# A selective-scan and expert kernel: first loads split, first batch's u by Silu, step bias folded into its matmul, experts' rounded halves copied on ScalarE

### What is the reference?

```python
x = x + ssm(ctx, z=layernorm(x))           # 4 batches, state of 16 per channel
    xc = causal_conv4(in_proj_w @ ctx);  u = silu(xc + conv_b)
    dt_lo, Bm, Cm = split(x_proj_w @ u)    # 8, 16, 16 rows
    delta = softplus(dt_proj_w @ dt_lo + dt_proj_b)
    state = state * exp(delta * A) + (delta * u) * Bm;  y = sum(state * Cm)
    y = (y + D * u) * silu(z)
x = x + experts(layernorm(x))              # 8 experts of 256x256, top 2, RMS norm
x = x + attention(layernorm(x), ctx)
x = x + low_rank_mixture(layernorm(x))
```

### What does the change do?

- The first load is cut in two (the convolution's weights, then the rest), and batch 0's ctx gets a load of its own, ahead of the other three batches'.
- u of batch 0 comes from two Silu activations; batches 1 to 3 keep tanh, half and product.
- The projection's rows are reordered (B, C, step) and a row of ones is added below; the step's matmul reads all 41 rows, with zeros for B and C and the bias as the last weight row. So Abs is one instruction without bias, and the separate Relu pass goes: delta takes max(., 0) straight from PSUM.
- z of batch 0 is transposed into bank pA. xc of the next batch then waits for delta, and for the gate as before.
- The copies that make ew_hi move from VectorE to ScalarE.
- The lists of all engines are reordered.

```diff
-            sp.dma_start(early_sb[:, :], early).then_inc(early_in, 16)
-            sp.dma_start(ctx[:, :, DC - 1:], ctxT).then_inc(ctx_in, 16)
+            sp.dma_start(early_sb[:, 0:FIRST], early[:, 0:FIRST]).then_inc(first_in, 16)
+            sp.dma_start(ctx[:, 0, DC - 1:], ctxT[:, 0]).then_inc(ctx0_in, 16)
+            sp.dma_start(early_sb[:, FIRST:], early[:, FIRST:]).then_inc(early_in, 16)
             sp.dma_start(dtp[:, :], dt_projT).then_inc(dtp_in, 16)
+            sp.dma_start(ctx[:, 1:, DC - 1:], ctxT[:, 1:]).then_inc(ctx_in, 16)
...
+                    if b == 0:
+                        for h in range(H):
+                            i = fn(u[:, h], halves(pP[:, :])[:, h], ACT.Silu, bias=cst["conv_b"][:, h:h + 1])
+                        i.then_inc(first_u_done, 1)
+                        return
...
-                    for h in range(H):
-                        i = fn(sp_abs[:, h], halves(pP[:, :])[:, h], ACT.Abs, bias=cst["dt_b"][:, h:h + 1])
-                    i.then_inc(sp_abs_done.sem, 1)
-                if (b := at("sp_pos")) is not None:
-                    wait(act, dt_mm, b)
-                    wait(act, delta_done, b - 1)
-                    wait(act, u_done, b)
-                    for h in range(H):
-                        i = fn(sp_pos[:, h], halves(pP[:, :])[:, h], ACT.Relu, bias=cst["dt_b"][:, h:h + 1])
-                    i.then_inc(sp_pos_done.sem, 1)
+                    fn(sp_abs[:, :, :], halves(pP[:, :]), ACT.Abs).then_inc(sp_abs_done.sem, 1)
...
+                        fn(expert_piece(ew_hi_r, k), expert_piece(ew_raw, k), ACT.Copy).then_inc(experts_hi, 1)
...
-                    v.tensor_tensor(delta[:, b % 2], sp_pos[:, :, :], sp_log[:, :, :], ALU.add).then_inc(delta_done.sem, 1)
+                    v.scalar_tensor_tensor(delta[:, b % 2], halves(pP[:, :]), 0.0, sp_log[:, :, :], ALU.max, ALU.add).then_inc(delta_done.sem, 1)
...
-                        v.tensor_copy(expert_piece(ew_hi_r, k), expert_piece(ew_raw, k)).then_inc(experts_hi, 1)
...
+                    wait(pe, delta_done, b - 1)
                     wait(pe, gate_done, b - 1)
...
-                        i = mm(halves(pP[:, :])[:, h], dtp[:, h * P:(h + 1) * P], dtBC[0:DR, :], True, True)
+                        i = mm(halves(pP[:, :])[:, h], dtp[:, h * P:(h + 1) * P], dtBC[:, :], True, True)
...
-                    transposes(pP[:, :], zn).then_inc(zT_done.sem, 1)
+                    transposes(bank_z(b)[:, :], zn).then_inc(zT_done.sem, 1)
```

More of the change, by code:

```diff
@@ L36 @@
 DS, DC, DR = 16, 4, 8
+BCD = 2 * DS + DR
 E = 8
@@ L50 @@
 A_LEAST, RESTART = 1e-30, 1e33
-EARLY = [("in_projT", D), ("conv_w", DC * D), ("conv_b", H), ("x_projT", H * (DR + 2 * DS)), ("dt_b", H),
+FIRST = D + DC * D + H
+EARLY = [("in_projT", D), ("conv_w", DC * D), ("conv_b", H), ("x_projT", H * (DR + 2 * DS)),
          ("Dskip", H), ("A_log", H * DS), ("ident", P)]
@@ L63 @@
     "sp": {
-        "x": ((0,),), "BC_rows": ((1, 6, 13, 17),),
-        "BC": ((2, 8, 14, 19), (4, 9, 15, 20), (5, 11, 16, 21), (7, 12, 18, 22)), "late": ((3,),),
-        "eb_rows": ((10,),), "store": ((23, 24, 25, 26, 27, 28, 29, 30),),
+        "x": ((0,),), "BC_rows": ((1, 7, 13, 18),),
+        "BC": ((2, 8, 14, 19), (3, 9, 15, 20), (4, 10, 16, 22), (6, 11, 17, 23)), "late": ((5,),),
+        "eb_rows": ((12,),), "store": ((21, 24, 25, 26, 27, 28, 29, 30),),
     },
     "pool": {
-        "g_rstd": ((0, 1, 19, 27),), "du": ((2, 16, 45, 76),),
@@ L70 @@
-        "dBu": ((3, 21, 50, 81), (4, 22, 51, 83), (5, 23, 52, 87), (6, 26, 56, 89), (7, 28, 59, 90), (8, 29, 60, 94),
[4 rows of a table removed]
-        "esum": ((38, 57, 75, 92, 109, 122, 132, 140), (40, 58, 78, 95, 111, 124, 133, 141)),
-        "ynw": ((46, 64, 88, 105, 119, 129, 135, 144),), "yrms": ((47, 65, 91, 106, 118, 131, 137, 145),),
-        "a_rstd": ((54, 73, 98, 110, 125, 134, 139, 146),), "b_rstd": ((61, 85, 108, 117, 130, 138, 143, 147),),
+        "g_rstd": ((0, 6, 20, 28),), "du": ((1, 14, 44, 80),),
@@ L78 @@
+        "dBu": ((2, 21, 49, 82), (3, 22, 51, 83), (4, 23, 53, 87), (5, 25, 55, 89), (7, 26, 58, 95), (8, 29, 61, 97),
[4 rows of a table added]
+        "esum": ((37, 56, 75, 91, 108, 121, 131, 140), (39, 57, 76, 94, 111, 123, 133, 141)),
+        "yrms": ((47, 64, 85, 106, 118, 130, 138, 144),), "ynw": ((50, 65, 84, 104, 120, 128, 139, 143),),
+        "a_rstd": ((52, 70, 92, 110, 127, 135, 142, 146),), "b_rstd": ((59, 78, 96, 117, 134, 137, 145, 147),),
     },
     "act": {
-        "uth": ((0, 12, 37, 81),), "dtBC": ((1, 15, 43, 86),), "sp_abs": ((2, 17, 46, 91),),
@@ L81 @@
-        "sp_pos": ((3, 19, 48, 89),), "sp_exp": ((4, 23, 49, 98),), "zn": ((5, 9, 40, 79),),
-        "sp_log": ((6, 27, 66, 102),), "zth": ((7, 20, 50, 97),),
[3 rows of a table removed]
[L86 to L94, removed]
+        "uth": ((0, 21, 44, 89),), "dtBC": ((1, 24, 48, 92),),
@@ new lines @@
+        "experts_hi": ((2,), (3,), (4,), (7,), (9,), (16,), (17,), (23,)), "sp_abs": ((5, 27, 50, 98),),
+        "sp_exp": ((6, 28, 52, 101),), "sp_log": ((8, 30, 55, 106),),
[4 rows of a table added]
+        "aexp": ((37, 77, 129, 170),), "att": ((39, 80, 132, 178),), "attT": ((41, 82, 144, 189),),
+        "xn1": ((51, 67, 96, 120, 146, 166, 190, 194),), "xh": ((53, 69, 102, 124, 148, 173, 193, 204),),
+        "gth": ((57, 76, 108, 135, 155, 177, 196, 207),),
+        "silu": ((59, 79, 112, 137, 157, 181, 199, 208), (60, 84, 114, 139, 158, 185, 200, 209), (64, 85, 118, 142,
+            162, 186, 201, 217), (65, 91, 121, 143, 168, 188, 202, 218)),
@@ L95 @@
+        "combT": ((72, 97, 125, 150, 172, 192, 210, 220),), "yss": ((78, 104, 133, 159, 180, 197, 216, 223),),
+        "xn2T": ((88, 111, 138, 164, 195, 203, 222, 225),), "xn3": ((95, 127, 151, 182, 205, 211, 226, 229),),
+        "xn3T": ((99, 131, 163, 183, 206, 213, 227, 230),), "h1": ((103, 134, 167, 187, 212, 215, 228, 232),),
+        "alpha": ((109, 145, 171, 191, 214, 219, 231, 234),), "avxT": ((117, 153, 175, 198, 221, 224, 233, 235),),
     },
     "dve": {
-        "u": ((0, 27, 66, 127),), "experts_hi": ((1,), (3,), (4,), (5,), (6,), (9,), (16,), (17,)),
@@ L98 @@
-        "experts_lo": ((2,), (7,), (10,), (12,), (13,), (14,), (23,), (28,)), "g_stats": ((8, 11, 19, 61),),
-        "delta": ((15, 47, 103, 155),), "gate": ((18, 37, 83, 151),),
-        "scan": ((20, 59, 121, 195), (22, 64, 125, 199), (24, 69, 131, 203), (29, 72, 133, 208), (31, 75, 142, 209),
[6 rows of a table removed]
-            120, 191, 277)), "split_small": ((43,),), "amax": ((44, 105, 177, 256),), "arec": ((51, 111, 184, 260),),
-        "gated": ((62, 123, 197, 280),), "m_stats": ((65, 70, 126, 136, 204, 224, 283, 285),),
@@ L109 @@
-        "m_mv": ((67, 85, 129, 140, 207, 228, 284, 287),), "xl": ((73, 100, 143, 182, 217, 263, 290, 311),),
-        "logit": ((76, 104, 148, 187, 221, 267, 291, 313),), "top": ((78, 106, 150, 189, 223, 268, 293, 315),),
-        "gap": ((80, 107, 153, 192, 226, 269, 294, 316),), "topf": ((82, 109, 159, 194, 229, 274, 298, 318),),
[3 rows of a table removed]
-        "a_stats": ((116, 160, 215, 247, 282, 306, 325, 341),), "a_mv": ((117, 163, 218, 249, 286, 309, 326, 342),),
-        "x3": ((135, 173, 227, 253, 292, 314, 335, 344),), "b_stats": ((137, 190, 233, 255, 295, 317, 336, 345),),
@@ L117 @@
-        "b_mv": ((141, 196, 240, 265, 296, 323, 338, 346),), "lg2": ((158, 211, 257, 297, 321, 330, 347, 351),),
-        "lmax": ((162, 222, 259, 299, 322, 332, 348, 352),), "avx": ((170, 232, 262, 303, 328, 333, 350, 353),),
-        "lrec": ((174, 230, 272, 302, 327, 337, 349, 355),), "xout": ((193, 250, 278, 308, 334, 343, 354, 356),),
+        "experts_lo": ((0,), (1,), (3,), (4,), (25,), (28,), (37,), (48,)), "g_stats": ((2, 6, 17, 62),),
+        "delta": ((5, 31, 69, 148),),
+        "scan": ((7, 50, 113, 187), (9, 52, 117, 192), (11, 57, 120, 201), (14, 61, 123, 202), (15, 64, 131, 213),
[6 rows of a table added]
+            183, 269)), "gate": ((13, 34, 83, 164),), "later_u": ((20, 56, 122),), "amax": ((41, 98, 177, 245),),
@@ new lines @@
+        "arec": ((44, 103, 181, 255),), "split_small": ((51,),), "gated": ((53, 114, 188, 271),),
+        "m_stats": ((58, 73, 126, 132, 199, 219, 274, 279),), "m_mv": ((60, 80, 129, 150, 203, 227, 276, 283),),
+        "xl": ((65, 92, 137, 174, 212, 250, 284, 302),), "logit": ((68, 95, 141, 182, 215, 253, 287, 304),),
+        "top": ((70, 97, 143, 184, 218, 254, 288, 306),), "gap": ((72, 99, 146, 186, 221, 256, 289, 307),),
+        "topf": ((74, 101, 149, 190, 222, 258, 290, 308),),
[3 rows of a table added]
+        "a_stats": ((111, 151, 194, 236, 280, 293, 322, 332),), "a_mv": ((112, 156, 200, 240, 281, 297, 323, 333),),
@@ L120 @@
+        "x3": ((121, 161, 208, 246, 294, 303, 328, 335),), "b_stats": ((124, 163, 209, 260, 298, 305, 330, 336),),
+        "b_mv": ((127, 168, 210, 261, 300, 310, 331, 337),), "lg2": ((139, 196, 241, 275, 311, 317, 338, 341),),
```

(96 more changed lines are left out.)

### What does the profiler show before the change?

The page is one execution under the profiler, slowest core; times in us unless marked ns, Lnnn a source line. Parts: engine busy times, 40 slices in busy tenths (PEclk is TensorE's granted clock), DMA queues, the critical chain, the costliest instruction groups (busy, mean ns, idle before and its releaser), DMA issues. The chain is left out here.

```text
span 258.7 us, 4024 instructions
## 1 busy us (share of the span) xinstructions
PE 223.5 (86%) x1132; PEld 170.6 (66%) x1132; DVE 203.4 (79%) x396; ACT 186.5 (72%) x438; POOL 168.7 (65%) x236
## 2 busy tenths in 40 slices
PE   8682967649679898999999989999999999989884
PEld 5451744438457676858767876887877869777562
DVE  2188879999999999999999999999996354445422
ACT  2239367875689999999999799599569485674340
POOL 3016825578598898899789799888767554380400
PEclk9955577777988999999999999999999999999999
DMA  7939819472049000049720000000000000000001
GB/s 258 403 124 367 340 38 291 168 206 121 0 111 345 39 1 3 1 104 340 312 64 0 21 3 1 0 4 20 1 0 23 0 0 24 0 3 20 23 0 41
DMA packets 7526, 24.70 MB, mean 95 GB/s; under 512 B 1224, under 2 KB 2896, under 8 KB 7120
## 3 DMA queue, kind: packets, MB, share of 16 engines
q1 hardware_dynamic: 7504, 24.44, 26.9%
HBM read 23.24 MB, written 1.18 MB: 94 GB/s over the span
## 5 line engine op out<-in xcount | busy, mean ns | idle before, releaser
L460 POOL TENSOR_TENSOR dBu<-du,Brep 128x512 f32<-128x512 f32 x64 | 82.4, 1296 | 19.1 <-DVE dA L806 18.9
L806 DVE TENSOR_TENSOR_SCAN dA<-dA,dBu 128x512 f32<-128x512 f32 x64 | 77.2, 1217 | 0.7 <-POOL dBu L460 0.2
L615 ACT ACTIVATE dA<-delta,negA_n 128x256 f32<-128x256 f32 x128 | 55.0, 466 | 10.6 <-DVE hC L819 10.2
L997 PE MATMUL yT<-early_sb,hC 128*128 128x128 f32 x256 | 40.7, 292 | 6.7 <-DVE hC L819 6.4
L819 DVE TENSOR_TENSOR hC<-dA,Crep 128x512 f32<-128x512 f32 x64 | 42.8, 678 | 3.2 <-PE yT L997 2.6
L997 PEld LDWEIGHTS yT<-early_sb,hC 128*128 128x128 f32 x256 | 31.0, 149 | 16.1 <-DVE hC L819 11.8
L629 ACT ACTIVATE ew_raw<-ew_raw,whalf 128x256 f32<-128x256 f32 x64 | 35.0, 594 | 4.5 <-POOL whalf L496 3.5
L746 DVE TENSOR_TENSOR ew_raw<-hE,ew_raw 128x512 f32<-128x512 f32 x32 | 21.6, 679 | 11.0 <-ACT ew_raw L629 10.9
L916 PE MATMUL hE<-ew_hi,xh 128*128 128x512 f32 x64 | 28.8, 450 | 1.0 <-DVE ew_raw L746 0.7
L916 PE MATMUL hE<-ew_lo,xh 128*128 128x512 f32 x64 | 25.5, 398 | 0.0
L916 PE MATMUL hE<-ew_hi,xl 128*128 128x512 f32 x64 | 25.4, 398 | 0.0
(11 more groups left out here) (179 smaller groups left out, 471.5 us busy)
## 6 DMA issues: line engine op xcount, KB each, us to landing
Brep<-BC_rows SPq DMA_DIRECT2D x16, 512.0 KB, 7.1
Crep<-BC_rows SPq DMA_DIRECT2D x16, 512.0 KB, 8.0
ew_raw<-experts SPq DMA_DIRECT2D x1, 2048.0 KB, 9.7
late_sb<-late SPq DMA_DIRECT2D x1, 1950.0 KB, 9.9
xin<-x SPq DMA_DIRECT2D x1, 1024.0 KB, 11.7
out<-xout SPq DMA_DIRECT2D x8, 128.0 KB, 1.9
early_sb<-early SPq DMA_DIRECT2D x1, 763.0 KB, 4.5
ctx<-ctxT SPq DMA_DIRECT2D x1, 512.0 KB, 6.0
```

Source lines behind the costliest of these rows:

```text
L460: nc.gpsimd.tensor_tensor(dBu[:, n % 2], du[:, b % 2], rows(Brep, b, n).unsqueeze(1).to_broadcast([P, H, L]), ALU.mult).then_inc(dBu_done. ...
L615: i = fn(halves(dA[n % 2][:, :])[:, h], delta[:, b % 2, h], ACT.Exp, scale=negA_n[:, h * DS + n:h * DS + n + 1])
L806: v.tensor_tensor_scan(out=dA[n % 2][:, :], data0=dA[n % 2][:, :], data1=dBu[:, n % 2].rearrange("p h l -> p (h l)"), initial=0.0, op0=ALU ...
L997: i = nc.tensor.matmul(halves(yT[:, :])[:, k, h * P:(h + 1) * P], hC[:, n % 2, h, k * P:(k + 1) * P], ident, is_transpose=True, start=Fals ...
```

### What were the times without the change?

| what | value |
|---|---|
| time, median of 3 (lowest to highest) | 260.35 us (259.69 to 260.54) |
| the profiled execution: its own time / its span | 260.5 us / 258.7 us |
| busy share of the span: TensorE, VectorE, ScalarE, GpSimd | 86%, 79%, 72%, 65% |
| first scan of batch 0 starts | 26.40 us |
| VectorE busy from 45 to 70 us / 70 to 100 us / 100 to 130 us | 24.08 of 25 / 29.69 of 30 / 29.80 of 30 us |
| TensorE busy from 100 to 130 us / 160 to 190 us / 220 us to the end | 29.07 of 30 / 29.41 of 30 / 32.69 of 39 us |

### What was expected?

A serial chain was taken to bound the kernel until the first scan, VectorE from there. The prelude's terms summed to about 2.2 us, 1.9 us of it kept at the end: 258.4 us, 8 times in 10 between 255.2 and 261.0.

### Faster or slower?

Change in run time: +0.99%.

The changed kernel takes 261.67 us (median of 10, 260.45 to 263.71) against 259.81 us (median of 10, 257.42 to 261.60) for the kernel before, compared anew on the same chips: a ratio of 1.0099, 95% interval 1.0055 to 1.0143. It is slower: by 1.9 us in the medians, by 2.6 us by the ratio, which goes by fast runs alone. The profiled spans are 259.9 us against 258.7 us, so the two traces show 1.2 us of it.

What follows compares the result with a forecast made beforehand.

Steps and rivals of the forecast that it cites:

- 2.2 us of lead at the first scan: Prelude: the shortened serial chain brings the first scan, at 26.40 us before, about 2.2 us earlier.
- The convolution: Prelude: with smaller loads it starts when the warm-up matmuls end, no longer waiting for ctx, gaining 0.58 us.
- Silu in place of tanh, half and product: Prelude, u of batch 0: two Silu passes take about 1.0 us instead of 2.42, a gain of 1.4 us.
- One more load: Prelude, before the softplus: Silu probably needs a table without Exp, so one more load costs 1.28 us.
- What follows u: Prelude: dropping the Relu pair and moving z's normalisation from between Exp and Ln gains about 1.4 us, against a 1.28 us load.
- I expect 1.9 us of the gain at the end: Whole kernel: of about 2.2 us gained at the first scan, 1.9 us reaches the end, giving 258.4 us.
- the rival: Behind the first scan: displaced work falls between batch 0's dependent scans, reordered lists add waits; 3 us extra, 262 us; slower: 0.20.
- VectorE's displaced work: Behind the first scan: about 3 us of moved VectorE work, mostly taken up by idle time between 25 and 45 us.
- The reading that VectorE sets the pace behind the first scan: From the first scan on: VectorE is the limit, busy 24.08 of 25 us between 45 and 70 us.

### Why was the prediction wrong?

258.4 us was forecast, with a range from 255.2 to 261.0 us; the kernel takes 261.67.

**The main cause** is the new order of the lists behind batch 0. In the changed kernel's trace the stages from y, the gated output, of batch 0 to the last output take 192.34 us, in the kernel before 189.43. With the new prelude and the old order behind it (and a Relu pass back in two batches) they take 189.39 us, and the ratio to the kernel before falls from 1.0099 to 0.9977. With the old prelude and the new order they take 193.49 us and the ratio is 1.0142. So the new order costs 1.2 to 1.4% with either prelude, an estimate of 3.2 to 3.7 us.

**About half of that, 1.37 of the 2.91 us in the traces, is TensorE's clock.** In the new order TensorE was busy for 2.62 of the 6 us after 64 us; then its granted clock was 0.50, the 1.2 GHz level, from 72 to 80 us, up to and under the first unit's expert matmuls, which took 0.63 us each instead of 0.39. In the kernel before, busy for 3.65 of the same 6 us, it was at that level for about 3.4 us. Seven dummy matmuls in the idle time made that 4.96 us, kept the clock at 1.00 and brought y of batch 1 forward by 1.37 us. The ratio went from 1.0099 to 1.0031, though the two intervals overlap (1.0055 to 1.0143, 0.9993 to 1.0069). The Trainium skill, in "TensorE: Matmul & The Clock Gate", Part 1: The HAM clock gate, says that the clock is gated by how busy the array has lately been; the traces agree, with 2.62 us ahead of the fall and 4.96 us where it did not fall.

**The rest, 1.54 us, is spread and its cause is open**: 0.58 us in batch 1, 0.2 in batch 2, and 0.76 in batch 3 and the tail together. Up to y of batch 3 it is +2.53 us and behind it -1.77, and much the same in the two other kernels with the new order from y of batch 0 on; TensorE's busy time there rose by 1.81 us and fell by 2.01, so this is largely work that moved from one side of that point to the other. In batch 1 one VectorE product took 1.77 us instead of 0.68, also with the dummy matmuls. What each of these costs, and which exchange of pieces brings it, was not separated.

**Step by step.** The prelude: 2.2 us of lead at the first scan were forecast (the terms as given add up to 2.1), 1.72 measured. The convolution gained 0.95 us instead of 0.58; it no longer waited, and the warm-up matmuls ahead of it ended 0.21 us earlier as well. Silu in place of tanh, half and product was to gain 1.4 us; it gained 0.18, as Silu's own table load came only after the convolution and stood on the chain. One more load was counted; there were two more on the chain, Silu's and Exp's. What follows u gained the remaining 0.5 us or so, where 0.1 was forecast. The Trainium skill, in "ScalarE: Activation LUTs", Table sets, names a set that holds both Exp and Ln; in this program Exp and Ln each got a load of 1.28 us, at 16.70 and 19.16 us.

The step that failed is "I expect 1.9 us of the gain at the end". First, and most, it put the new order of the later batches at nothing. That order entered the forecast only as the rival, "the reordered lists add waits in the last units", priced at 262 us; it cost 2.91 us in the traces. The rival was near the result in time, though about half of its mechanism was another: a clock that fell in batch 1.

Second, VectorE's displaced work was forecast to vanish almost wholly into gaps. It was 2.5 us (38.74 against 36.26 us busy from first scan to y of batch 0). In the first pair of profiles it did vanish: VectorE's idle time in that stretch fell from 3.75 to 1.30 us, and 1.69 of the 1.72 us of lead were left at y of batch 0. But three profiles of the old code and order reached that point at 66.41, 64.37 and 64.93 us, three of the new at 64.72, 64.94 and 64.72. The quicker two of the old ones had only 1.89 and 2.16 us of idle time to fill, and against them nothing of the lead is left there. With the new prelude and the old order behind it the interval of the ratio, 0.9941 to 1.0014, ends short of the forecast too: a gain of 1.5 us at the most, where 1.9 was expected. What sets the old profiles apart is batch 1's convolution ahead of the first transposes, 6.48 us in the latest of them against 5.60 and 5.84. That this is the clock's doing fits the rows but is not shown: eleven dummy matmuls in the old prelude, the one experiment on it, did not hold the clock up (0.72 from 26 to 32 us).

The reading that VectorE sets the pace behind the first scan also fell short: in batch 1 it waited 1.4 us for ScalarE, which had waited for TensorE's slow matmuls.

### What carries over to other kernels?

A change that shortens a prelude and reorders everything behind it is two changes; size the second from the stages behind the prelude, batch by batch, before counting the first. Work moved from an idle stretch into the busiest engine's stretch has to be charged in full unless the gap that takes it can be pointed at, and is there in more than one profile. When an order leaves TensorE half idle just ahead of its heaviest work, look at the granted clock there.

### What did the runs show of the hardware?

Matmuls whose results nothing reads made the changed kernel faster: with seven more, TensorE's busy time fell from 220.0 to 218.5 us, because later ones ran at the full clock (an expert matmul in 0.39 instead of 0.63 us). And the same program prefix varied by 2 us up to y of batch 0 between profiles (66.41, 64.37 and 64.93 us), which is as much as the whole change was meant to bring.
